# A four-layer graph network in one kernel: eight-head softmax reciprocals split in three bf16 parts, transposed once and spread over the heads by picking products, with new lists of the order of steps

### Which function is being tuned?

```python
h = relu(layernorm(x)); x = x + L0(h, adj)        # GAT, 4 heads, then one, then a feed-forward block
h = relu(layernorm(x)); x = x + L1(h, adj)        # below
h = relu(layernorm(x)); x = x + L2(h, adj)        # a sum over neighbours
h = relu(layernorm(x)); x = x + L3(h, adj)        # GAT, one head

# L1: b = 128 graphs, n = 128 nodes, 8 heads of 32
q, k, v = (split_heads(h @ W.T + bias) for W, bias in ...)
scores = einsum('bhqd,bhkd->bhqk', q, k) / sqrt(32); scores[adj == 0] = -inf
out = einsum('bhqk,bhkd->bhqd', softmax(scores), v)
return merge_heads(out) @ Wo.T + bo
```

### What was edited?

The 16 reciprocals of a node are no longer copied 32 times. GpSimd splits them into three bf16 parts (`F_fcopy`, four small operations), TensorE transposes the 48 columns once in bf16 (`F_fT`), VectorE copies the 48 rows out (`F_fTc`), and TensorE makes the 128x512 tile by four bf16 products with a constant 0/1 matrix (`F_pick`) that picks the three rows of a head and adds them (`F_rT`). `F_rTc` and `F_on` stay. `F_pick` is built by GpSimd in the setup, where `F_fT_t` is cleared also; `wk_w`, a staging tile of a weight, gets memory of its own. The first statistics (`A_stats`) no longer wait for `A_moments`. All four lists are new; their offsets are counted from another step, so only differences within them, and between them, mean something. What is not shown is the registration of the new steps.

```diff
 PE_ORDER = """
-E_am:6 B_ol.1:2 C_hT:3 F_o:5 F_rT:5 D_v:4 C_hid:3 A_s.0:1 E_zT3:6 B_oh.1:2 A_wh_hi.1:1 F_out:5 A_s.1:1 E_h:6 C_ffn:3
-B_wh0.1:2 D_q:4 B_wh1.1:2 A_pT.0:1 E_fT:6 B_wh2.1:2 A_pT.1:1 E_s:6 B_wh3.1:2 A_zT:0 F_s:4 B_ol.0:1 E_pT:6 C_fT:2 A_f:0
-E_o:6 C_s:2 B_oh.0:1 E_zT:5 A_wh_hi.0:0 A_wh_lo.0:0 C_pT:2 E_m.0:5 F_pTa.0:4 B_wh0.0:1 B_wh1.0:1 C_o:2 A_wh_lo.1:0
-F_pTb.0:4 D_zT:3 F_pTa.1:4 E_m.1:5 B_wh2.0:1 B_wh3.0:1 F_pTb.1:4 D_k:3
+B_wh0.0:3 E_m.0:7 F_pTa.0:6 B_wh1.0:3 B_wh2.0:3 F_pTb.0:6 D_zT:5 B_wh3.0:3 E_m.1:7 C_hT:4 B_ol.1:3 D_k:5 F_pTb.1:6
+E_am:7 A_s.0:2 F_pTa.1:6 C_hid:4 D_v:5 F_fT:6 F_o:6 A_wh_hi.1:2 E_zT3:7 F_rT:6 B_oh.1:3 C_ffn:4 A_pT.0:2 A_s.1:2 E_h:7
+B_wh0.1:3 D_q:5 B_wh1.1:3 A_zT:1 E_fT:7 B_wh2.1:3 B_wh3.1:3 F_out:6 A_f:1 A_pT.1:2 E_s:7 B_ol.0:2 C_fT:3 F_s:5 C_s:3
+E_pT:7 A_wh_lo.0:1 E_o:7 B_oh.0:2 A_wh_hi.0:1 C_pT:3 E_zT:6 A_wh_lo.1:1 C_o:3
 """.split()
 ACT_ORDER = """
-A_whc_lo.0:1 B_highh.0:2 E_mjhigh.0:6 F_pTca.0:5 F_expb.1:5 F_pTcb.0:5 D_high:4 C_oexp.0:3 C_oexp.1:3 E_mjhigh.1:6
-B_whc.0:2 F_pTca.1:5 F_pTcb.1:5 D_kc:4 C_hhigh:3 A_whc_lo.1:1 B_negl.1:2 F_high:5 B_expl.1:2 C_hidc:3 A_leaky.0:1
-E_hT3:6 B_negh.1:2 C_high:3 B_exph.1:2 A_whc_hi.1:1 B_highl.1:2 B_highh.1:2 A_leaky.1:1 A_exp.0:1 A_exp.1:1 E_hc:6
-D_qc:4 A_attn.0:1 A_attn.1:1 E_leaky:6 B_whc.1:2 A_high:0 E_exp.0:6 E_exp.1:6 E_attn:6 B_negl.0:1 F_expa.0:4 C_leaky:2
-A_fround:0 B_expl.0:1 E_high:5 B_negh.0:1 C_exp.0:2 C_exp.1:2 B_highl.0:1 B_exph.0:1 F_expb.0:4 C_attn:2 F_expa.1:4
-A_whc_hi.0:0
+A_attn.1:2 E_leaky:7 E_exp.0:7 E_exp.1:7 B_negl.0:2 E_attn:7 C_leaky:3 B_expl.0:2 F_expa.0:5 C_exp.0:3 C_exp.1:3
+A_whc_lo.0:1 B_negh.0:2 B_highl.0:2 C_attn:3 E_high:6 B_exph.0:2 F_expa.1:5 B_highh.0:2 F_expb.0:5 A_whc_hi.0:1
+C_oexp.0:3 E_mjhigh.0:6 C_oexp.1:3 F_pTca.0:5 D_high:4 B_whc.0:2 F_expb.1:5 E_mjhigh.1:6 C_hhigh:3 F_pTcb.0:5
+A_whc_lo.1:1 D_kc:4 B_negl.1:2 F_pTca.1:5 F_pTcb.1:5 A_leaky.0:1 C_hidc:3 C_high:3 B_expl.1:2 A_exp.0:1 B_highl.1:2
+A_whc_hi.1:1 E_hT3:6 B_negh.1:2 B_exph.1:2 F_high:5 A_leaky.1:1 E_hc:6 B_highh.1:2 A_attn.0:1 A_exp.1:1 A_high:0
+B_whc.1:2 D_qc:4 A_fround:0
 """.split()
 DVE_ORDER = """
-F_maxb.0:5 C_max.0:3 A_frest:1 C_max.1:3 B_hl.0:2 E_low:6 C_x1.1:4 F_maxb.1:5 B_lowl.0:2 D_stats.0:4 D_moments.0:4
-D_stats.1:4 D_moments.1:4 B_hh.0:2 C_recip:3 F_suma.0:5 D_z.0:4 D_z.1:4 E_mi.0:6 E_mjlow.0:6 F_sumb.0:5 F_suma.1:5
-A_stats.0:0 A_stats.1:0 A_moments.0:0 D_low:4 F_sumb.1:5 A_moments.1:0 C_min:3 C_h.0:3 E_mjlow.1:6 F_recip:5 E_mi.1:6
-F_rb:5 C_h.1:3 E_x3:6 E_stats3.0:6 E_stats3.1:6 E_moments3.0:6 C_hlow:3 E_moments3.1:6 F_rTc:5 F_on:5 E_z3.0:6
-E_z3.1:6 D_vc:4 B_hl.1:2 F_low:5 A_max.0:1 B_hh.1:2 B_lowl.1:2 F_x2:5 A_max.1:1 E_stats.0:5 C_y:3 A_z.0:0 A_recip.0:1
-C_stats.0:3 A_norm.0:1 A_recip.1:1 E_stats.1:5 A_norm.1:1 C_moments.0:3 A_z.1:0 E_moments.0:5 E_moments.1:5 E_fTc:6
-C_stats.1:3 C_g.0:3 E_z.0:5 C_moments.1:3 E_max.0:6 E_max.1:6 C_g.1:3 A_low:0 F_maxa.0:4 F_maxa.1:4 C_fTc:2 E_recip:6
-E_z.1:5 E_left.0:6 E_left.1:6 C_x1.0:3
+E_moments3.0:8 E_stats3.1:8 E_moments3.1:8 E_z3.0:8 E_z3.1:8 A_max.0:3 F_fTc:7 D_vc:6 B_hl.1:4 F_rTc:7 A_recip.0:3
+F_on:7 A_norm.0:3 B_lowl.1:4 A_z.1:2 B_hh.1:4 A_max.1:3 C_y:5 F_low:7 A_stats.0:1 C_stats.0:5 C_moments.0:5
+C_stats.1:5 C_g.0:5 A_recip.1:3 A_stats.1:1 C_moments.1:5 A_low:2 E_fTc:8 A_norm.1:3 C_x1.0:5 F_x2:7 E_stats.0:7
+E_stats.1:7 A_frest:2 E_max.0:8 E_moments.0:7 E_max.1:8 C_fTc:4 E_moments.1:7 C_g.1:5 F_maxa.0:6 F_maxa.1:6
+A_moments.0:1 E_recip:8 A_moments.1:1 E_z.0:7 E_left.0:8 C_max.0:4 C_max.1:4 E_left.1:8 B_hl.0:3 E_z.1:7 C_x1.1:5
+D_stats.0:5 C_recip:4 D_stats.1:5 F_maxb.0:6 B_lowl.0:3 E_low:7 D_moments.0:5 D_moments.1:5 B_hh.0:3 F_maxb.1:6
+F_suma.0:6 D_z.0:5 D_z.1:5 E_mjlow.0:7 C_min:4 E_mi.0:7 C_h.0:4 C_h.1:4 F_sumb.0:6 D_low:5 F_suma.1:6 F_sumb.1:6
+E_mi.1:7 E_mjlow.1:7 F_recip:6 A_z.0:1 C_hlow:4 E_x3:7 E_stats3.0:7
 """.split()
 POOL_ORDER = """
-A_fleft:3 A_fright:3 A_rstd:2 E_right:9 E_rstd3:8 C_hb:5 C_low:5 B_lowh.1:4 D_xb:6 E_fcopy:8 E_rstd:7 C_xb:2 C_fcopy:4
-C_rstd:5 E_xb:7 D_rstd:5 B_lowh.0:3
+E_rstd3:7 C_low:4 E_fcopy:7 B_lowh.1:3 C_rstd:4 C_fcopy:3 C_xb:1 E_rstd:6 A_fleft:1 E_xb:6 D_rstd:4 B_lowh.0:2
+A_rstd:0 A_fright:1 C_hb:3 E_right:7 F_fcopy:5 D_xb:4
 """.split()
 
...
         ident_bf = sb("ident_bf", [P, P], BF16)
         pick = sb("pick", [P, H0, P], BF16)
         pickq = sb("pickq", [P, H0])
+        F_pick = sb("F_pick", [P, G * K, HPC, DH], BF16)
         left_keep, left_ones = sb("left_keep", [P, 1]), sb("left_ones", [P, 1])
         right_keep, right_ones = sb("right_keep", [P, H0]), sb("right_ones", [P, H0])
         adj_i = sb("adj_i", [P, P], I32)
...
         deg = sb("deg", [P, 1])
         minus_half = sb("minus_half", [P, G])
         eps = sb("eps", [P, G])
-        zeros = sb("zeros", [P, 2 * G])
+        F_zeros = sb("F_zeros", [P, G * HEADS_L1])
+        zeros = F_zeros[:, 0:2 * G]
         PRODUCTS = 2
         wa_dot = sb("wa_dot", [P, K, 2, H0])
...
         F_s_t = sb("F_s_t", [P, G, HEADS_L1, P])
         F_pT = sb("F_pT", [P, G, HEADS_L1, P])
         F_m, F_sum, F_rec = (sb(n, [P, G, HEADS_L1]) for n in ("F_m", "F_sum", "F_rec"))
-        F_rb_t, F_rT_t = sb("F_rb_t", [P, G, D]), sb("F_rT_t", [P, K * W])
+        wk_w, F_rT_t = sb("wk_w", [P, K, D]), sb("F_rT_t", [P, K * W])
+        F_f3, F_frest_t = sb("F_f3", [P, 3 * G * HEADS_L1], BF16), sb("F_frest_t", [P, G * HEADS_L1])
+        F_fT_t = sb("F_fT_t", [P, P], BF16)
         F_oT = high_low("F_oT", [P, K * W])
 
...
                  (wij_w[:, :, :], chunks(wijT)), (bl2_b[:, :], wide(b_l2)), (w3_w[:, :, 0:F3], chunks(w_l3)),
                  (a3_b[:, :], wide(a_l3.rearrange("t f one -> (t f one)")))]
         LOADED = 16 * len(loads)
-        ZEROED = 10
-        BUILT = ZEROED + 8
+        ZEROED = 12
+        BUILT = ZEROED + 11
         WA_DOTS, WOUT_DOTS, W3_DOTS = 2 * K * H0, 2 * KH, 2 * K
...
             pool.memset(pickq[:, :], 0.0).then_inc(consts_built, 1)
             pool.memset(minus_half[:, :], -0.5).then_inc(consts_built, 1)
             pool.memset(eps[:, :], EPS).then_inc(consts_built, 1)
-            pool.memset(zeros[:, :], 0.0).then_inc(consts_built, 1)
-            for t in (C_fT_t, E_fT_t):
+            pool.memset(F_zeros[:, :], 0.0).then_inc(consts_built, 1)
+            pool.memset(F_pick[:, :, :, :], 0.0).then_inc(consts_built, 1)
+            for t in (C_fT_t, E_fT_t, F_fT_t):
                 pool.memset(t[:, :], 0.0).then_inc(consts_built, 1)
             for t in wa_hl:
                 pool.memset(t[:, :, :].bitcast(F32), 0.0).then_inc(consts_built, 1)
...
                     .then_inc(consts_built, 1)
                 built += 1
                 pool.wait_ge(consts_built, built)
+            for part in range(3):
+                pool.affine_select(out=F_pick[:, :, :, :], in_=F_pick[:, :, :, :], compare_op=ALU.not_equal, fill=1.0,
+                                   base=-part * G * HEADS_L1, pattern=[[-HPC, G * K], [-1, HPC], [0, DH]],
+                                   channel_multiplier=1).then_inc(consts_built, 1)
+                built += 1
+                pool.wait_ge(consts_built, built)
             for q in range(P // QUAD):
                 pool.affine_select(out=pickq[:, :], in_=pickq[:, :], compare_op=ALU.not_equal, fill=1.0,
...
                     pool.tensor_tensor(part(2), frest, part(1), ALU.subtract).then_inc(signal, 1)
                 return step
 
+            def F_fcopy(p):
+
+                signal, n = S["F_fcopy"], G * HEADS_L1
+                part = [F_f3[:, n * k:n * (k + 1)] for k in range(3)]
+                f, frest = F_rec[:, :, :].rearrange("p g h -> p (g h)"), F_frest_t[:, :]
+                done(pool, "F_recip", p)
+                if p > 0:
+                    pool.wait_ge(S["F_rT"], RT_OPS * (p - 1) + 1)
+                pool.tensor_tensor(part[0], f, F_zeros[:, :], ALU.add).then_inc(signal, 1)
+                pool.wait_ge(signal, FCOPY_OPS * p + 1)
+                pool.tensor_tensor(frest, f, part[0], ALU.subtract).then_inc(signal, 1)
+                pool.wait_ge(signal, FCOPY_OPS * p + 2)
+                pool.tensor_tensor(part[1], frest, F_zeros[:, :], ALU.add).then_inc(signal, 1)
+                pool.wait_ge(signal, FCOPY_OPS * p + 3)
+                pool.tensor_tensor(part[2], frest, part[1], ALU.subtract).then_inc(signal, 1)
+
             def A_fleft(p):
 
...
 
             def x_there(g, p):
 
-                before(dve, "A_moments", g - 1)
                 dve.wait_ge(x_loaded, 16 * (p + 1))
 
...
 
                 both(dve, "F_suma", p)
                 both(dve, "F_sumb", p)
+                if p > 0:
+                    dve.wait_ge(S["F_fcopy"], FCOPY_OPS * p)
                 dve.reciprocal(F_rec[:, :, :], F_sum[:, :, :]).then_inc(S["F_recip"], 1)
 
-            def F_rb(p):
-
-                done(dve, "F_recip", p)
-                before(dve, "F_rT", p)
-                dve.tensor_copy(F_rb_t[:, :, :].rearrange("p g (h d) -> p (g h) d", d=DH),
```

(30 more changed lines are left out.)

### Where does the old version spend its time?

The page is one execution under the profiler, slowest core; times in us unless marked ns, Lnnn a source line. Parts: engine busy times, 40 slices in busy tenths (PEclk is TensorE's granted clock), DMA queues, the critical chain, the costliest instruction groups (busy, mean ns, idle before and its releaser), DMA issues.

```text
span 2681.8 us, 64380 instructions
## 1 busy us (share of the span) xinstructions
PE 2580.8 (96%) x21761; PEld 2333.0 (87%) x21761; DVE 2304.7 (86%) x8352; ACT 2061.2 (77%) x5708; POOL 1248.4 (47%) x2015
## 2 busy tenths in 40 slices
PE   4899999999999999999999999999999999999985
PEld 3789999998998998999999999899999899999874
DVE  5689889889888888888888888888988988988884
ACT  4688788787787887877877877878878878878752
POOL 3545445444444444454454454454544544544431
PEclk9999999999999999999999999999999999999986
DMA  4000000000000000000000000000000000000000
GB/s 131 1 2 9 17 17 9 17 17 14 13 17 13 13 17 17 10 17 17 10 17 17 10 17 17 10 17 17 9 17 17 9 17 17 10 17 13 9 9 12
DMA packets 41286, 44.29 MB, mean 17 GB/s; under 512 B 2816, under 2 KB 40448, under 8 KB 40832
## 3 DMA queue, kind: packets, MB, share of 16 engines
q1 hardware_dynamic: 40816, 39.14, 4.6%
q10 hardware_dynamic: 144, 1.05, 0.1%
HBM read 23.40 MB, written 16.78 MB: 15 GB/s over the span
## 4 chain that ended last, share of the span: by engine, by line
PE 70%; ACT 20%; POOL 4%; issue 3%; DVE 2%; SPq 1%; DMA 0%; ACTq 0%; DVEq 0%; POOLq 0%
PE pA L1084 12%; PE pB L1191 11%; PE pE L1084 7%; PE pB L1158 7%; PE pB L1084 7%; ACT probs L579 7%; PE pF L1315 4%; PE pC L1084 3%; ACT pA L573 3%; ACT B_h_high L613 2%; PE pF L1328 2%; PE pA L1302 2%; PE pC L1237 2%; ACT C_hid_t L649 2%; ACT whs L560 1%
## 5 line engine op out<-in xcount | busy, mean ns | idle before, releaser
L677 ACT ACTIVATE F_s_t<-F_s_t,F_m 128x128 f32<-128x128 f32 x1024 | 325.3, 395 | 0.9 <-DVE F_m L863 0.8
L1191 PE MATMUL pB<-wout_high,B_h_high 128*128 128x258 f32 x1024 | 307.4, 300 | 1.1 <-DVE B_h_low L897 1.1
L1191 PE MATMUL pB<-wout_low,B_h_high 128*128 128x258 f32 x1024 | 289.6, 283 | 0.0
L1191 PE MATMUL pB<-wout_high,B_h_low 128*128 128x258 f32 x1024 | 288.8, 282 | 0.0
L1158 PE MATMUL pB<-probs,whs 128*128 128x128 f32 x2048 | 285.4, 282 | 1.4 <-ACT wh L620 1.1
L1158 PEld LDWEIGHTS pB<-probs,whs 128*128 128x128 f32 x2048 | 254.2, 192 | 20.8 <-issue 2.4
L1084 PE MATMUL pA<-wh_high,A_hT_high 128*128 128x512 f32 x512 | 229.0, 447 | 9.5 <-POOL wh_low L388 8.4
L889 DVE SCALAR_TENSOR_TENSOR B_e<-B_e,pB 128x512 f32<-128x512 f32 x256 | 172.9, 675 | 71.7 <-ACT B_e L605 71.4
L464 POOL TENSOR_TENSOR B_h_low<-B_e,B_h_high 128x512 fp32r<-128x512 f32 x128 | 165.8, 1295 | 111.8 <-ACT B_h_high L613 111.8
L1084 PE MATMUL pA<-wh_high,A_hT_low 128*128 128x512 f32 x512 | 202.9, 396 | 0.0
L1084 PE MATMUL pA<-wh_low,A_hT_high 128*128 128x512 f32 x512 | 202.7, 396 | 0.0
(11 more groups left out here) (261 smaller groups left out, 10046.6 us busy)
## 6 DMA issues: line engine op xcount, KB each, us to landing
xs<-in_x SPq DMA_DIRECT2D x64, 256.0 KB, 2.7
out_x<-xs SPq DMA_DIRECT2D x64, 256.0 KB, 2.1
probs<-in_a_heads ACTq DMA_DIRECT2D x1, 1024.0 KB, 4.9
F_pT<-in_w_heads SPq DMA_DIRECT2D x2, 512.0 KB, 6.9
xs<-in_w_out SPq DMA_DIRECT2D x1, 1024.0 KB, 9.6
F_s_t<-in_wijT SPq DMA_DIRECT2D x1, 512.0 KB, 6.4
C_h_t<-in_a_out SPq DMA_DIRECT2D x1, 256.0 KB, 9.9
D_q_t<-in_w SPq DMA_DIRECT2D x1, 256.0 KB, 7.2
```

Of the source, the lines that this page charges most:

```text
L677: last = act.activation(F_s_t[:, s, h, :], F_s_t[:, s, h, :], ACT.Exp, scale=-1.0, bias=F_m[:, s, h:h + 1])
L1191: last = pe.matmul(pB[:, 0, 0:D + 2], a, w[:, k, :], start=(k == 0 and i == 0), stop=(k == KH - 1 and i == 2))
```

### How long did it take before?

| | before |
|---|---|
| time, median of 3 runs | 2682.75 us (2681.85 to 2684.97) |
| profiled execution, its time / its span | 2683.62 / 2681.8 us |
| TensorE (PE) busy | 2580.8 us, 96% |
| VectorE (DVE) / ScalarE (ACT) / GpSimd (POOL) busy | 2304.7 us, 86% / 2061.2 us, 77% / 1248.4 us, 47% |
| `F_rb`, the copy of the reciprocals on DVE | x64, median 516 ns |
| `F_rTc`, the copy of their transposition out of PSUM | x64, median 692 ns |
| the selects that build `pick` on POOL before the start | x3, mean 636 ns |
| POOL's split of the last layer's logits, four operations of one pair in the chain | 0.32, 0.21, 0.64 and 0.32 us |

### What happened to the run time?

Change in run time: -1.7%.

The changed kernel takes 2636.25 us (median of 4 runs, 2636.03 to 2638.98) against 2683.86 us for the kernel before beside it: ratio 0.9826, 95% interval 0.9814 to 0.9838, so 47 us or 1.7% less. The prediction was 2668 us with a range down to 2652 us: the direction was right, the size was not. A round, in what follows, is one pass of every engine through its list, in which one pair of graphs enters and one leaves.

A forecast was written before the change was run, and what follows sets the result against it. The prediction took TensorE to bound the kernel where the change acts. It counted 13 us less from the products and some 2 us from the lists, giving 2668 us, range 2652 to 2688.

The forecast's parts named there:

- 13 of the 15 us that were expected: Whole kernel: 13 us less from the products on TensorE's queue and some 2 us from the new lists.
- The new lists can win little in the middle, where only 5.6 us in 1000 are idle: Middle of the run: TensorE is busy 994.4 of 1000 us, so the lists win only some 2 us.
- The wait for GpSimd's split: TensorE waiting for the last layer's logits: 47.4 us over both queues, about 0.2 us a pair, could shrink by a few us.
- TensorE bounds it: Middle of the run: TensorE is the limit, busy 994.4 of 1000 us, against VectorE 889 and GpSimd 480.
- The 13 us of the operations: TensorE's queue: 0.59 us a pair removed, 0.15 and 0.24 us added, leaving 0.20 us a pair, 13 us.
- a cost of the switch: TensorE's four fp32 transpositions: some of their 0.59 us may come from switching after the products before, and would stay.
- The strongest way to the other side: Reciprocals' path over VectorE, GpSimd and TensorE, or bank pF: a new 0.4 us wait a round costs 26 us, giving 2694 us.
- The copy of 0.52 us: VectorE, off the path: it loses this copy, gains one of 48 rows, and has slack.
- the four operations given to GpSimd: GpSimd, off the path: about 1.5 us in all a pair, with half its time free.
- The 3 us of setup: GpSimd's selects and clears before anything may start: about 3 us of work, counted as 0 to 1 us.

The follow-up runs named there:

- third edit: Kernel before with E_fT and E_s later on TensorE, A_frest ahead of F_maxb.0 and, third, C_x1.0 behind E_low on VectorE: 2671.97 us, ratio 0.9967.

### Why was the prediction right in its direction and wrong in its size?

The kernel became 47 us faster because of its new lists, the orders in which the engines take their steps, and not because of its new operations. With the new lists and the old copy and four fp32 transpositions it took 2639.0 us, with both halves of the change 2636.3 us, with the new operations in the old lists 2705.9 us, and the kernel before 2683.0 us. A round of the pipeline, in which one pair of graphs enters and one leaves, lasts 39.956 us before, 39.244 with the new lists alone, 39.242 with all of the change. That the direction was right is in the main luck: 13 of the 15 us that were expected were to come from the operations.

**"The new lists can win little in the middle, where only 5.6 us in 1000 are idle" was the step that failed.** The 5.6 us were the idle time of PE in the windows. Its busy time runs on through a wait, since matmuls overlap and their ends are modelled. In the weight-load row the kernel before waits 11.5 + 6.7 us in 1000, or 0.46 + 0.27 = 0.73 us a round, for GpSimd's split of the last layer's logits and for a remainder that VectorE computes (A_frest); the changed kernel has neither wait, and its round is 0.71 us shorter. The term was 2 us and measured 44. The Trainium skill, page "Perfetto Trace Analysis", section "Identifying the Most-Contended Engine", says that matmul busy time is no good measure of how close a kernel is to roofline, and names the busy share of LDWEIGHTS as one of two that are. The trace agrees in part: matmul busy rose by 0.6%, weight-load busy from 905.1 to 921.0 us in 1000, by 1.8%, as a round with the same loads became 1.8% shorter. But the weight loads fill no more than 92% in the changed kernel, where TensorE's queue does limit the round: four products more in a round made it longer by their full 0.224 us.

**The wait for GpSimd's split was seen and halved.** The prediction took 47.4 us over both queues as about 0.2 us a pair. It is one wait seen twice: 0.46 us by the weight loads, 0.22 us by the matmuls whose modelled ends cover the rest. But even 0.46 us was no price. With TensorE coming to that step 0.7 us later, the time was 2685.7 us; with VectorE's A_frest earlier as well, 2683.3 us. In the old lists each wait taken away turned up at another step, at A_frest first, then at two others. The chain shows VectorE at work there in the strict order of its list; that several stretches between two meetings with TensorE were about equally long is how these runs read, not something that one of them shows. Only a third edit won, to 2672.0 us and a round of 39.768 us. The new lists have slack where the old ones had none: GpSimd's split ends 1.5 us before TensorE asks for it, in place of 0.05 us, and when it was made 1.8 us later the round grew by 0.31 us. That they win by loosening many such stretches at once is what these runs point to, and not shown. It may not be all: with the third edit TensorE's matmuls showed no idle time, 94% of the chain ran over TensorE, a wait of 0.34 us a round was left, and the round was 0.52 us longer than with the new lists. For the other 0.18 us, some 12 of the 44 us by this estimate, the order of TensorE's own list is an untested rival; moving one bf16 transposition in it changed the round by 0.12 us without any wait. Which moves make up the rest was not tried.

**A sign of it stood on the page.** The chain that ended last ran 70% over TensorE and 20% over ScalarE before, and 93% over TensorE after. In the round of the kernel before that follows 1514.68 us it left TensorE for ScalarE's list and GpSimd's split and came back at 1525.24 us, so 10.6 of 40 us ran elsewhere. A kernel whose matmuls are "busy" 99.4% of the middle while a quarter or more of its critical chain runs elsewhere is not held by TensorE alone. The prediction said that TensorE bounds it. The sign goes one way only: the kernel before with three edits to its lists had 94% of its chain on TensorE and won 9 of the 44 us.

**The 13 us of the operations were not there.** The prediction set 0.59 us for the four fp32 transpositions against 0.15 us for the new bf16 transposition and 0.24 us for the four picking products. The 0.59 us are a piece of the chain and hold the end of the overlapping products before; from the first start of the four to the next start behind them the timeline has 0.41 us. Without either way of turning the reciprocals the round is 38.766 us: the old four transpositions cost 0.478 us, the new five products 0.476. The new ones were read right, at 0.17 and 0.22 us from their starts to the next, but a further 0.09 us of their cost stands at other steps. The term was 13 us and measured 0 to 3. The prediction had warned of both ("a cost of the switch"), and then counted the full difference.

**The strongest way to the other side was real, in other lists.** The prediction feared that the reciprocals' new path over GpSimd, TensorE and VectorE would bring a wait of 0.4 us a round and 26 us. In the old lists it did: F_rT waited 0.7 us a round for the copy of 48 rows, and the kernel took 2705.9 us. In the new lists three steps lie between the transposition and the picking products, and the wait is absent.

**The rest held.** The copy of 0.52 us taken from VectorE and the four operations given to GpSimd (0.9 us of work in a round, where 1.5 was expected) were off the path: VectorE's busy time fell from 889 to 871 us in 1000 and GpSimd's rose from 480 to 507, with no gain or loss to be seen. The 3 us of setup cost nothing: with F_pick built later the kernel took 2638.4 us.

### What carries over to other kernels?

Before calling a stretch bound by TensorE, read the waits of the weight loads and the share of the critical chain that runs over other engines; matmul busy time shows neither. And when no wait is left, the order of TensorE's own list can still cost: one step moved made a round 0.12 us longer here. In a pipeline of fixed lists a visible wait is a place where slack ran out, not a price: taking it away won 0 us at two places here, singly and together, while reordering all lists won 44. When a change brings both new operations and a new order, run each alone; here the half that gave the change its name was worth 0 to 3 us.

### What did the runs show of the hardware that was not expected?

- Four fp32 transpositions of 128x128 (0.478 us) cost TensorE as much as one bf16 transposition of 48 columns and four bf16 products of 128 columns (0.476 us), though the bf16 transposition and the four products, when doubled, add only 0.066 + 0.224 us. The other 0.19 us a round (0.07 by the whole times, which are coarser) is open.
- Placing a bf16 transposition directly behind bf16 products, rather than behind fp32 ones, made the round 0.12 us longer with the new operations and with the old ones (39.367 and 39.366 us). No wait was added.
- A wait of 0.5 us in the trace came with 0.31 us a round in the changed kernel, and taking it away won nothing in the kernel before.
- A weight load put down to "issue" was in one place a wait for another engine: 0.34 us before a transposition, up to the end of ScalarE's exponentials (1532.79 us against 1532.78).
